# Maxima and cross shift of attention's first item, between the outputs of the last four projection batches

## The chip, the cores and the metric

One core of a Trainium2 chip runs the kernel. The metric is device time in microseconds of one execution; less is better. TensorE is called PE, VectorE DVE, ScalarE ACT in the profile's rows, GpSimd POOL and SyncE SP.

## What is computed

A gated cross-attention block and a mixture-of-experts block on x (8 x 512 x 256) with a context of 8 x 1601 x 128, all in fp32 accuracy. The change lies in the attention, whose reference is, cut to what matters:

```python
q, k, v = heads(x @ Wq + bq), heads(x @ Wk + bk), heads(x @ Wv + bv)
att = where(causal, einsum('bhqd,bhkd->bhqk', q, k) * scale, -inf)
y = einsum('bhqk,bhkd->bhqd', softmax(att), v)
qc, kc, vc = heads(x @ Wcq + bcq), heads(ctx @ Wck + bck), heads(ctx @ Wcv + bcv)
y = y + einsum('bhqk,bhkd->bhqd', softmax(einsum('bhqd,bhkd->bhqk', qc, kc) * scale), vc)
```

with 16 heads of 16 columns, x layer-normalised ahead of it.

## The kernel before, in words

Two stages matter. **The projection** (`stage_project`) goes through 8 batches. A batch has 23 outputs in PSUM (`outs`, numbered k): k 0 to 3 are the queries (self and cross, 512 columns), 4 and 5 the self keys, 6 and 7 the self values, 8 to 15 the cross keys (402 or 400 columns), 16 to 22 the cross values. fp32 accuracy comes from three matmuls on split operands (`mm3`: high and low parts). The outputs go through `NBANK` = 6 banks in turn. DVE evicts queries and values, ScalarE the keys (`split`, `rank`); SP writes each to DRAM (`q_rows`, `k_rows`, `v_items`; the semaphores `s_wr`), and loads the next x and context. Between outputs DVE also makes the next batch's layer norm (statistics ahead of k 1, normalisation ahead of k 4, which waits for a power that POOL computes from the variance), x's low part (ahead of k 9) and the context's low part (at the end); ScalarE makes the high parts, and PE transposes the next x ahead of k 8.

**Attention** (`stage_attend`) goes through 32 items, an item being 4 heads of one batch. For each, the rows of keys and queries are loaded from DRAM three times over into `kraw` and `qraw`, and split into a high and a low part by two passes (`split_rows`: a tensor_scalar, then a tensor_tensor; `split_keys` over 4,226 columns, `split_queries` over 2,048) on POOL. Then come the maxima: 32 tiles of cross keys (a pair of matmuls of 402 columns and a DVE reduction each), a join, and 8 tiles of own keys. PE transposes the maxima, DVE splits them (the shift), and SP writes them as further rows of Q, so that the scores come out with the maximum subtracted. Scores, exponentials (ScalarE) and weighted values follow. The order is written out by hand in the string `ORDER`: an item's scores (S) and values (A) are interleaved with the next item's maximum tiles (M), shifts (H) and outputs (O). Item 0's own tiles stand ahead of it, by the line `events = take(streams, "M" * NMX + "H" + "M" * (NM - NMX) + "SS")`.

Item 0's rows are loaded on ScalarE's queue in batches 5 and 6 (`body(B - 3, True, 0)`, `body(B - 2, True, 1)`; `load_rows`, L212 and L216) and split by POOL behind its last power. Item 1's are loaded by SP once attention has begun (`load(1)`, `load_queries(1)`), and split by POOL (`keys(1)`, `queries(1)`).

## Time and profile before

| | us |
|---|---|
| median of 3 runs | 2436.79 (2435.43 to 2436.82) |
| the profiled execution's own time | 2434.74 |
| its span, first to last instruction | 2433.0 |

The span begins with the projection, to about 190 us; attention follows to some 1,500 us, then the rest. Times in the rows are microseconds from the span's start. "Idle before" stands in square brackets, with what ended it. A queue's name with a q behind it (ACTq, SPq) is the issue of DMAs by that engine. The granted clock is the share of full speed that TensorE's clock had.

### The profile page before, as it was taken

Reading aid. Unit: us, or ns where it says so; the run is one execution under the profiler, and the core shown is the slowest. Engines: PE = TensorE matmul, PEld = TensorE weight load, DVE = VectorE, ACT = ScalarE, POOL = GpSimd, SP = SyncE. Lnnn points to the kernel's source line nnn. Section 1 sums busy time; section 2 is a strip of 40 time slices with the busy share of each in tenths; the row PEclk is TensorE's granted clock in tenths of the full one; section 3 lists DMA queues with packets and bytes.
Section 4 is the critical chain, followed back from the end, with each engine's and each line's share of the span. In section 5 each row is a group of like instructions: output and inputs, shape, how many; then the busy total and the mean of one; then the engine's idle time right before and its main releaser. Section 6 shows DMA issues by size and latency. Waiting matters only on the chain. (4 is left out here: it accounts for less than half of the span.)

```text
span 2433.0 us, 55819 instructions
## 1 busy us (share of the span) xinstructions
PE 2321.1 (95%) x20454; PEld 1487.2 (61%) x20454; DVE 1845.9 (76%) x3107; ACT 1556.6 (64%) x3328; POOL 1081.4 (44%) x663
## 2 busy tenths in 40 slices
PE   7997999999999999999999999898999989999996
PEld 7984444444444444444444444597888868878785
DVE  6768999999999999999999998386434644644647
ACT  3332888888888888888888888653344423433443
POOL 0225756564747464656555561115233252332514
PEclk9996999999999999999999999988999999999998
DMA  6998665545464546454554530552344323312623
GB/s 246 332 319 158 101 102 79 88 79 90 75 90 76 88 82 87 84 86 84 82 89 78 93 60 13 161 192 85 98 132 134 90 75 99 110 68 86 189 82 109
DMA packets 172466, 272.01 MB, mean 112 GB/s; under 512 B 48276, under 2 KB 115064, under 8 KB 170808
## 3 DMA queue, kind: packets, MB, share of 16 engines
q1 hardware_dynamic: 158856, 231.81, 42.7%
q0 software_dynamic: 12288, 33.57, 4.5%
q10 hardware_dynamic: 1072, 3.23, 0.6%
q8 instruction: 165, 2.70, 0.5%
q14 instruction: 85, 0.70, 0.1%
HBM read 165.20 MB, written 101.98 MB: 110 GB/s over the span
## 5 line engine op out<-in xcount | busy, mean ns | idle before, releaser
L867 ACT ACTIVATE at_P<-at_ST 128x512 f32<-128x512 f32 (+4 forms) x2176 | 1091.7, 558 | 234.6 <-PE at_ST L910 188.0
L820 DVE TENSOR_REDUCE f_part<-at_R 128x2 f32<-128x804 f32 x1024 | 953.1, 989 | 45.5 <-PE at_R L898 27.7
L925 PE MATMUL at_OP<-at_P,at_V 128*32 128x256 f32 x8192 | 621.7, 383 | 3.6 <-ACT at_O L875 0.8
L910 PE MATMUL at_ST<-at_Q,at_K 64*128 64x512 f32 (+4 forms) x1428 | 324.5, 428 | 1.2 <-ACT at_P L867 0.9
L925 PEld LDWEIGHTS at_OP<-at_P,at_V 128*32 128x32 f32 x8192 | 172.8, 108 | 249.0 <-ACT at_P L867 185.1
L808 POOL TENSOR_SCALAR_AFFINE_SELECT at_P<-at_P 128x512 f32<-128x512 f32 x128 | 81.6, 637 | 495.9 <-ACT at_P L867 495.9
L898 PE MATMUL at_R<-at_K,at_Q 64*128 64x402 f32 x1344 | 272.3, 401 | 2.0 <-POOL at_Q L116 2.0
L910 PEld LDWEIGHTS at_ST<-at_Q,at_K 64*128 64x128 f32 (+1 forms) x1428 | 155.1, 181 | 127.3 <-ACT at_P L867 114.0
L817 DVE TENSOR_REDUCE f_mx<-at_R 128x2 f32<-128x256 f32 (+3 forms) x256 | 204.5, 820 | 35.2 <-PE at_R L891 29.5
L1056 POOL DMA_INDIRECT sorted<-c_XR,c_IDX x128 | 127.9, 1000 | 227.2 <-DVE c_bcmp L1132 85.7
L1849 POOL DMA_INDIRECT ex_gb<-expert_rows,c_IDX x128 | 126.9, 992 | 227.8 <-DVE ex_ab L1906 133.6
L1906 DVE TENSOR_TENSOR ex_ab<-ex_bank,ex_sg 128x256 f32<-128x256 f32 x148 | 62.7, 423 | 217.3 <-ACT ex_sg L1989 186.1
L898 PEld LDWEIGHTS at_R<-at_K,at_Q 64*128 64x128 f32 x1344 | 126.0, 184 | 142.5 <-DVE f_part L820 105.5
L116 POOL TENSOR_TENSOR at_K<-f_kraw,at_K 128x4226 fp32r<-128x4226 f32 x21 | 194.1, 9244 | 1.7
L1989 ACT ACTIVATE ex_sg<-ex_bank 128x256 f32<-128x256 f32 x148 | 56.9, 385 | 191.1 <-PE ex_bank L100 169.3
L910 PE MATMUL at_ST<-f_Q,f_K 64*128 64x512 f32 (+4 forms) x748 | 170.1, 430 | 0.8 <-ACT at_P L867 0.5
L898 PE MATMUL at_R<-f_K,f_Q 64*128 64x402 f32 x704 | 151.0, 425 | 8.3 <-DVE f_part L820 6.7
L98 PE MATMUL ex_bank<-c_WH,ex_xbL 128*128 x296 | 143.2, 484 | 0.0
L898 PEld LDWEIGHTS at_R<-f_K,f_Q 64*128 64x128 f32 x704 | 68.7, 192 | 87.7 <-DVE f_part L820 70.0
L910 PEld LDWEIGHTS at_ST<-f_Q,f_K 64*128 64x128 f32 (+1 forms) x748 | 80.9, 183 | 64.8 <-ACT at_P L867 61.0
L100 PE MATMUL ex_bank<-c_WH,ex_xbH 128*128 x296 | 117.1, 396 | 0.0
L99 PE MATMUL ex_bank<-c_WL,ex_xbH 128*128 x296 | 116.9, 395 | 0.0
(252 smaller groups left out, 4524.0 us busy)
## 6 DMA issues: line engine op xcount, KB each, us to landing
f_kraw<-k_rows SPq DMA_DIRECT2D x372, 88.0 KB, 5.3
f_qraw<-q_rows SPq DMA_DIRECT2D x372, 64.0 KB, 2.8
expert_rows<-ex_rb SPq DMA_DIRECT2D x148, 128.0 KB
ex_xb<-sorted SPq DMA_DIRECT2D x72, 256.0 KB
v_items<-pj_vbuf SPq DMA_DIRECT2D x8, 2176.0 KB, 8.1
f_kraw<-k_rows SPq DMA_DIRECT2D x186, 88.1 KB, 5.7
k_rows<-pj_kpart SPq DMA_DIRECT2D x16, 800.5 KB, 4.2
sorted<-f_zero SPq DMA_DIRECT2D x74, 128.0 KB, 3.9
```

What stands on the lines that cost most here:

```text
L98: pe.matmul(out, wL, xH, start=start, stop=False)
L99: pe.matmul(out, wH, xL, start=False, stop=False)
L100: return pe.matmul(out, wH, xH, start=False, stop=stop)
L116: pool.tensor_tensor(out, raw, out.bitcast(F32), ALU.subtract).then_inc(s_lo, 1)
L817: dve.tensor_reduce(maxima(SELF)[:, :, p, q], buf[:, :, 0:(q + 1) * P], AX.X, ALU.max).then_inc(s_drain, 1)
L820: dve.tensor_reduce(part[:, :, p, q, c], buf[:, :, 0:XC], AX.X, ALU.max).then_inc(s_drain, 1)
L867: act.activation(Pt[(NKT * n + s) % NP][0:rows, h, c0:T], ST[(NST * n + s * G + h) % NB][0:rows, c0:T], ACT.Exp, scale=SCALE).then_inc(s_e ...
L898: ins = pe.matmul(buf[:, h, 0:XC], Q[u][r0:r0 + 64, CROSS, p, q * P:(q + 1) * P], K[u][r0:r0 + 64, p, at:at + XC], start=True, stop=True)
L910: pe.matmul(ST[t % NB][0:rows, c0:T], K[n % NU][half, p, keys], Q[n % NU][half, kind, p, c0:T], start=True, stop=True).then_inc(s_st, 1)
L925: ins = pe.matmul(OP[32 * h:32 * h + 2 * D, at], V[n % 2][0:rows, key_tile(s), h, :], Pt[(NKT * n + s) % NP][0:rows, h, at], start=s in (0 ...
L1056: pool.indirect_dma_start(XS[h], bass.IndirectOffsetOnAxis(ap=self.IDX[h][:, j, t:t + 1], axis=0), XR[:, h * self.HT + t, :], None).then_i ...
L1849: pool.indirect_dma_start(gb[n % NGB][j][:, :], None, RS[h], bass.IndirectOffsetOnAxis(ap=R.IDX[h][:, j, t:t + 1], axis=0)).then_inc(s_ga[ ...
```

## The change

- In batches 4 to 7 of the projection, behind the outputs k 1, 3, ... 19 (and k 21 in batch 7), PE computes one of 41 uses of a pair of banks R: item 0's 32 cross tiles, the transposes of the cross shift, the 8 own-key tiles (`fill`). DVE reduces it behind its own work for the same output (`drain`). The first waits until item 0's keys and queries are split.
- R takes two banks; the outputs have four (`NBANK` 6 to 4). ScalarE evicts the queries too.
- Item 0's rows are loaded in batch 2 (zeros and 18 DMAs, three ahead of each of the evictions k 0 to 5), item 1's in batch 5 in the same places. POOL splits item 0's keys and queries behind DVE's normalisation for batch 4, and the power for batch 5 comes behind that. `first.clear` and the masks are earlier.
- ScalarE issues the shift's four writes in batch 7 ahead of k 10.
- At the start of attention POOL splits item 1's queries, and DVE item 1's keys (two passes, `s_k1`); SP loads item 2's keys once DVE has read `kraw`. The memset of the second V waits for the projection's writes, that of the first doesn't.
- The tile's matmuls and reductions are moved unchanged into functions that both stages call. Tensors of attention are allocated in another order.

```diff
+SELF, CROSS = 0, 1
+XC = 402
+XOFF = [0, 400, 800, TC - XC]
+MTILES = [("x", p, q, c) for p in range(2) for q in range(QT) for c in range(4)]
+NMX = len(MTILES)
+MTILES += [("s", p, q) for p in range(2) for q in range(QT)]
+NM = len(MTILES)
...
+def max_products(pe, m, buf, Q, K, idm, mqm):
...
+def max_reduce(dve, m, buf, part, mx):
...
+def max_join(dve, part, mx):
...
+def shift_transposes(pe, kind, buf, mx, idf):
...
+        self.sh = [r_.sb(f"sh{k}", [G * QT, 2, P], F32R) for k in range(2)]
+        self.s_shd = [r_.sem(f"shd{k}") for k in range(2)]
...
-        NBANK = 6
+        NBANK = 4
         acc = [r_.ps(f"acc{i}", [P, T]) for i in range(NBANK)]
         tps = [r_.ps(f"tps{c}", [P, T]) for c in range(KC)]
+        R = r_.ps("R", [P, 2, T])
...
-        split = [k for k, o in enumerate(outs) if o[0] in "kc"]
+        split = [k for k, o in enumerate(outs) if o[0] in "qkc"]
...
-        plain = [k for k, o in enumerate(outs) if o[0] not in "kc"]
+        plain = [k for k, o in enumerate(outs) if o[0] not in "qkc"]
...
+        uses = [("max", m) for m in range(NMX)] + [("shift",)] + [("max", m) for m in range(NMX, NM)]
+        MB = B // 2
+        order = {(b, k): [] for b in range(MB, B) for k in range(NO)}
+        rest = list(enumerate(uses))
+        for b in range(MB, B):
+            for k in range(1, 20, 2):
+                order[b, k].append(rest.pop(0))
+        order[B - 1, NO - 2].append(rest.pop(0))
...
-                for n in range(4):
+                power(0)
+                power(1)
+                pool.wait_ge(s_xn, QT * 2 + 1)
+                first.clear(pool)
+                power(2)
+                power(3)
+                pool.wait_ge(s_xn, QT * 4 + 1)
+                const.masks(pool)
+                power(4)
+                pool.wait_ge(s_xn, QT * 5 + 1)
+                pool.wait_ge(first.s_ld, 16 * 6)
+                first.split_keys(pool, first.K, 1)
+                pool.wait_ge(first.s_qld, 16 * 14)
+                first.split_queries(pool, first.Q, 2)
+                for n in range(5, B):
                     power(n)
-                pool.wait_ge(s_xn, QT * 4 + 1)
-                first.clear(pool)
-                const.masks(pool)
-                for n in range(4, B):
-                    power(n)
-                pool.wait_ge(s_xn, QT * B + 1)
-                pool.wait_ge(first.s_ld, 16 * 6)
-                first.split_keys(pool, first.K, 0)
-                pool.wait_ge(first.s_qld, 16 * 14)
-                first.split_queries(pool, first.Q, 0)
...
+                def drain(i, use):
+                    dve.wait_ge(s_mf, i + 2)
+                    if use[0] == "max":
+                        max_reduce(dve, use[1], R, first.part, first.mx).then_inc(s_md, 1)
...
+                        for i, use in order[tiles, k] if tiles else ():
+                            drain(i, use)
...
-                        if early == 0 and rank[k] == 0:
+                        if item == 0 and rank[k] == 0:
                             first.load_zeros(act)
-                        if early is not None and rank[k] in (0, 3, 6):
-                            first.load_rows(act, early, rank[k] // 3, QS, KS)
+                        if item == 1 and rank[k] == 0:
+                            act.wait_ge(first.s_lo, 2)
+                        if item is not None and rank[k] < 6:
+                            first.load_rows(act, rank[k] % 2, rank[k] // 2, QS, KS, item)
+                        if shift and k == NSELF + 2:
+                            act.wait_ge(s_md, drained[uses.index(("shift",))] + 1)
+                            first.shift_rows(act, first.Q, CROSS)
...
-                with act.Fori(0, B - 3) as b:
+                with act.Fori(0, 2) as b:
                     body(b, True)
-                body(B - 3, True, 0)
-                body(B - 2, True, 1)
-                body(B - 1, False)
+                body(2, True, 0)
+                with act.Fori(3, 5) as b:
+                    body(b, True)
+                body(5, True, 1)
+                body(6, True)
                 first.load_values(act, VS)
+                body(B - 1, False, None, True)
...
+                def fill(i, use):
+                    pe.wait_ge(s_md, (drained[i - 1] if i else 0) + 1)
+                    if i == 0:
+                        pe.wait_ge(first.s_lo, 2)
...
+                        ins = max_products(pe, use[1], R, first.Q, first.K, const.idm, const.mqm)
+                    else:
+                        ins = shift_transposes(pe, CROSS, R, first.mx, idf)
+                    ins.then_inc(s_mf, 1)
...
                         ins.then_inc(s_out, 1)
+                        for i, use in order[tiles, k] if tiles else ():
+                            fill(i, use)
...
-        events = take(streams, "M" * NMX + "H" + "M" * (NM - NMX) + "SS")
+        take(streams, "M" * NM + "H")
+        events = take(streams, "SS")
...
-                    sp.wait_ge(first.s_lo, 2 * n - 1)
+                    sp.wait_ge(*((s_k1, 2) if n == 2 else (first.s_lo, keys_split(n - 1))))
...
                 batch_written(0)
-                load(1)
-                load_queries(1)
                 load_values(1)
-                shift_rows(0, CROSS)
                 load(2)
                 load_queries(2)
...
-                for n in WRITES:
-                    pool.wait_ge(first.s_wr[n], written(n, B))
-                for u in range(2):
-                    pool.memset(V[u][:, :, :, D:2 * D], 1.0).then_inc(s_one, 1)
+                pool.memset(V[0][:, :, :, D:2 * D], 1.0).then_inc(s_one, 1)
...
                 values(0)
-                pool.wait_ge(s_v, 1)
-                keys(1)
                 queries(1)
+                for n in WRITES:
+                    pool.wait_ge(first.s_wr[n], written(n, B))
+                pool.memset(V[1][:, :, :, D:2 * D], 1.0).then_inc(s_one, 1)
...
+                dve.wait_ge(first.s_ld, keys_in(1))
+                dve.tensor_scalar(K[1][:, :, 0:NK], first.kraw[:, :, 0:NK], first.low[:, 0:1], 1.0, ALU.mult, ALU.mult
+                                  ).then_inc(s_k1, 1)
+                dve.wait_ge(s_k1, 1)
+                dve.tensor_tensor(K[1][:, :, 0:NK], first.kraw[:, :, 0:NK], K[1][:, :, 0:NK].bitcast(F32), ALU.subtract
+                                  ).then_inc(s_k1, 1)
...
+                        if e[2] == 0 and n == 1:
+                            pe.wait_ge(s_k1, 2)
+                        ins = max_products(pe, e[2], buf, Q[n % NU], K[n % NU], idm, mqm)
```

On PE, the end of the second query output and the begin of the third in a batch (`pj_acc` is an output's bank, `pj_R` the pair R, `f_K` and `f_Q` item 0's split keys and queries); first before, then with the change in batch 4:

```order
L99 MATMUL pj_acc<-pj_xL,pj_wH 128x512
L100 MATMUL pj_acc<-pj_xH,pj_wH 128x512
L542 REGISTER_ALU
L98 MATMUL pj_acc<-pj_xH,pj_wL 128x512 [waits pj_fin]
L99 MATMUL pj_acc<-pj_xL,pj_wH 128x512
```

```order
L97 MATMUL pj_acc<-pj_xL,pj_wH 128x512
L98 MATMUL pj_acc<-pj_xH,pj_wH 128x512
L137 MATMUL pj_R<-f_K,f_Q 128x402 [waits f_lo,pj_md]
L137 MATMUL pj_R<-f_K,f_Q 128x402
L96 MATMUL pj_acc<-pj_xH,pj_wL 128x512 [waits pj_fin]
L97 MATMUL pj_acc<-pj_xL,pj_wH 128x512
```

The pair of a tile has come between, with a wait for POOL's split (`f_lo`) and for DVE's reduction of the tile before (`pj_md`).

On ScalarE, the begin of the batch that loads item 0's rows (`f_kraw`, `f_qraw` the rows as loaded); before, this is batch 5, with the change batch 2:

```order
L207 DMA f_qraw<-f_zero 16x2048
L212 DMA f_kraw<-k_rows 16x2x2113
L216 DMA f_qraw<-q_rows 16x2x512 x2
L497 ACTIVATE pj_kpart<-pj_acc,pj_bcol 128x512 [waits pj_out,f_wr_k0]
L497 ACTIVATE pj_kpart<-pj_acc,pj_bcol 128x512 [waits pj_out,f_wr_k1]
```

```order
L263 DMA f_qraw<-f_zero 16x2048
L275 DMA f_kraw<-k_rows 16x2x2113
L279 DMA f_qraw<-q_rows 16x2x512 x2
L593 ACTIVATE pj_qpart<-pj_acc,pj_bcol 128x512 [waits pj_out,f_wr_q0]
L275 DMA f_kraw<-k_rows 16x2x2113
L279 DMA f_qraw<-q_rows 16x2x512 x2
L593 ACTIVATE pj_qpart<-pj_acc,pj_bcol 128x512 [waits pj_out]
```

The first eviction behind the loads is now that of the first output, and three more DMAs stand ahead of each of the next five.

On PE, the begin of attention's scores (`at_ST`) of item 0 and of item 1's maxima (`at_R`); before, 88 rows of item 0's maxima stand between the branch into the stage and this:

```order
L910 MATMUL at_ST<-f_Q,f_K 128x512 [waits at_shd1]
L910 MATMUL at_ST<-f_Q,f_K 128x512 x2
L910 MATMUL at_ST<-f_Q,f_K 128x512 [waits at_ex]
L898 MATMUL at_R<-at_K,at_Q 128x402 [waits f_lo,at_drain]
L898 MATMUL at_R<-at_K,at_Q 128x402
```

```order
L982 UNCONDITIONAL_BRANCH [waits barrier_Pool_Activation_PE_DVE_SP_release]
L992 MATMUL at_ST<-f_Q,f_K 128x512 [waits f_shd1]
L992 MATMUL at_ST<-f_Q,f_K 128x512 x2
L992 MATMUL at_ST<-f_Q,f_K 128x512 [waits at_ex]
L137 MATMUL at_R<-at_K,at_Q 128x402 [waits at_k1,f_lo]
L137 MATMUL at_R<-at_K,at_Q 128x402
```

Item 0's scores are the stage's first work, and item 1's first tile waits for DVE's key split (`at_k1`) and POOL's query split (`f_lo`).

## Rows read from the trace of the kernel before

**Rows 1.** Windows: length, busy time (instructions) of each engine, granted clock, DMA share, GB/s.
```profile
100.44:121.42 20.98, 20.98 (x134) 19.57 (x132) 15.10 (x38) 8.39 (x13) 1.01 (x1) 1.00 0.87 323
121.42:144.10 22.68, 21.45 (x134) 19.53 (x133) 15.01 (x38) 8.39 (x13) 1.01 (x1) 1.00 0.95 269
144.10:169.46 25.36, 22.76 (x132) 20.84 (x131) 14.79 (x38) 8.47 (x13) 1.53 (x2) 0.93 1.00 335
...
189.50:232.80 43.30, 30.17 (x120) 13.55 (x118) 37.10 (x46) 2.08 (x4) 23.35 (x9) 0.54 0.85 151
```

**Rows 2.** Timeline of PE: start, duration, engine, line, operation, out<-in, count [idle before].
```profile
191.37 0.64 PE L898 MATMUL at_R<-f_K,f_Q 64*128 64x402 f32 x4 [1.64 <-PEq L291]
...
193.81 0.70 PE L898 MATMUL at_R<-f_K,f_Q 64*128 64x402 f32 x2 [0.20 <-DVE f_part L820]
...
232.84 0.70 PE L898 MATMUL at_R<-at_K,at_Q 64*128 64x402 f32 x2 [1.96 <-POOL at_Q L116]
```

**Rows 3.** Timeline of DVE: value evictions, item 0's maxima, maxima inside attention.
```profile
185.85 4.65 DVE L438 TENSOR_TENSOR pj_vbuf<-pj_acc,pj_bvrow 128x256 f32<-128x256 f32 x13 [3.26 <-PE pj_acc L100]
191.85 28.96 DVE L820 TENSOR_REDUCE f_part<-at_R 128x2 f32<-128x804 f32 x32 [1.35 <-PE at_R L898]
...
251.11 11.28 DVE L820 TENSOR_REDUCE f_part<-at_R 128x2 f32<-128x804 f32 x12 [0.31 <-PE at_R L898]
```

**Rows 4.** Timeline of POOL, 172 to 268 us.
```profile
172.85 10.80 POOL L116 TENSOR_TENSOR f_K<-f_kraw,f_K 128x4226 fp32r<-128x4226 f32 x1
...
198.94 1.95 POOL L781 MEMSET at_V<- 128x1088 f32 x2 [8.53 <-DMA v_items<-pj_vbuf]
200.84 1.09 POOL L763 COPY at_V<-f_vraw 128x1088 f32<-128x1088 f32 x1
...
216.91 9.12 POOL L116 TENSOR_TENSOR at_K<-f_kraw,at_K 128x4226 fp32r<-128x4226 f32 x1
226.12 1.98 POOL L114 TENSOR_SCALAR at_Q<-f_qraw,f_low 128x2048 fp32r<-128x2048 f32 x1
228.18 4.52 POOL L116 TENSOR_TENSOR at_Q<-f_qraw,at_Q 128x2048 fp32r<-128x2048 f32 x1
...
242.56 3.80 POOL L114 TENSOR_SCALAR at_K<-f_kraw,f_low 128x4226 fp32r<-128x4226 f32 x1 [8.70 <-DMA f_kraw<-k_rows]
...
267.65 0.64 POOL L808 TENSOR_SCALAR_AFFINE_SELECT at_P<-at_P 128x512 f32<-128x512 f32 x1 [5.22 <-ACT at_P L867]
```

**Rows 5.** Timeline of DVE: context remainder (twice) and normalisation.
```profile
145.86 1.83 DVE L404 TENSOR_TENSOR pj_ctxL<-pj_ctxr,pj_ctxH 128x1602 fp32r<-128x1602 f32 x1 [0.94 <-ACT pj_ctxH L479]
...
152.31 1.38 DVE L394 TENSOR_SCALAR pj_xn<-pj_xin,pj_st,pj_rstd 128x256 f32<-128x256 f32 x4
...
171.33 3.12 DVE L404 TENSOR_TENSOR pj_ctxL<-pj_ctxr,pj_ctxH 128x1602 fp32r<-128x1602 f32 x1 [0.94 <-ACT pj_ctxH L479]
```

**Rows 6.** Timeline of ScalarE and its DMA queue: cross key evictions of batch 3, batch 5's begin.
```profile
92.14 4.47 ACT L497 ACTIVATE pj_kpart<-pj_acc,pj_bcol 128x402 f32<-128x402 f32 x8
...
123.32 1.79 ACTq L212 DMA_DIRECT2D f_kraw<-k_rows  x1
125.47 3.30 ACTq L216 DMA_DIRECT2D f_qraw<-q_rows  x2
128.87 0.69 ACT L497 ACTIVATE pj_kpart<-pj_acc,pj_bcol 128x512 f32<-128x512 f32 x1 [5.70 <-PE pj_acc L100]
```

**Rows 7.** View of the tensor v_items in the projection: the value writes' time to landing.
```profile
DMA to landing us min/median/max: 4.6/7.8/14.9
```

**Rows 8.** Timeline of PE: third output of batch 5, a maximum pair and its successor.
```profile
124.15 0.39 PE L98 MATMUL pj_acc<-pj_xH,pj_wL 128*128 128x512 f32 x1
...
250.62 0.45 PE L898 MATMUL at_R<-at_K,at_Q 64*128 64x402 f32 x2
250.91 0.40 PE L910 MATMUL at_ST<-f_Q,f_K 64*128 64x512 f32 x2
```

**Rows 9.** Timeline of SP's DMA queue: loads of item 2's keys.
```profile
226.05 8.26 SPq L680 DMA_DIRECT2D f_kraw<-k_rows  x18
```

More of the change, by code:

```diff
@@ L288, in writes @@
             return [k for k, o in enumerate(outs) if o[0] in "qkc" and o[3] == tag]
+        uses = [("max", m) for m in range(NMX)] + [("shift",)] + [("max", m) for m in range(NMX, NM)]
[6 more added lines that the diff above has]
+        order[B - 1, NO - 2].append(rest.pop(0))
+        assert not rest
+        drained, done = [], 0
+        for use in uses:
+            done += 2 if use in (("max", NMX - 1), ("shift",)) else 1
+            drained.append(done)
         r_.prime({s_fin.name: NPL, s_h.name: NSP})
@@ L452, in _ @@
                 ctx_low(0)
-                with dve.Fori(0, B - 1) as b:
+                with dve.Fori(0, MB) as b:
                     body(b, True)
-                body(B - 1, False)
+                for b in range(MB, B):
+                    body(b, b + 1 < B, b)
             @block.scalar
@@ L479, in ctx_high, with body @@
                     act.activation(ctxH[:, :], ctxr[:, :], ACT.Copy).then_inc(s_ctxH, 1)
-                def body(b, more, early=None):
+                def body(b, more, item=None, shift=False):
                     seen = set()
@@ L840, in output @@
                     t = buf[:, :, 0:T // 2].rearrange("p h (r e) -> p h r e", e=2 * D)
+                    if n == 0 and kind == CROSS:
+                        for w in WRITES:
+                            dve.wait_ge(first.s_wr[w], written(w, B))
                     dve.reciprocal(den[:, kind], t[:, :, :, D]).then_inc(s_rc, 1)
```

217 lines of the change are left out of this document (108 added, 109 removed).

## The prediction

> **What bounds the kernel now.** I went from stretches to engines to single waits. The windows by batch [rows 1] come first: in batch 4 of the projection PE is busy 20.98 of 20.98 us at the full clock, so each batch costs what PE does. Batches 5 and 6 take 22.68 and 25.36 us for the same work; in them ScalarE issues the loads of item 0's rows, and their DMA shares are 0.95 and 1.00 against 0.87. The last window shows the start of attention: 43.30 us with PE busy 30.17 of them at a mean granted clock of 0.54, near the lower of its two levels (1.2 GHz), while DVE is busy 37.10. There the bound is DVE, and PE's rows say how [rows 2]: each pair of maximum matmuls (0.70 us) is followed by 0.20 us that DVE ends, one tile every 0.90 us. DVE's own rows are 32 reductions in 28.96 us, after the last evictions of the projection [rows 3]. The start ends at 232.84, when PE takes up item 1's first maximum tile after 1.96 us that POOL ends; from 191.37 that is **41.47 us**. Behind it attention runs in a steady rhythm that the change leaves alone. So two numbers decide: how much sooner after the projection item 1's first maximum tile comes, and how much longer the projection becomes.
>
> **What is saved at the start.** The 40 maximum tiles, the join and the cross shift leave, and SP's 30 row loads of item 1 and its 4 shift writes too. What stays ahead of item 1's first maximum tile is the split of item 1's keys and queries, whose rows are now there already. POOL does one V memset (half of 1.95), the V copy (1.09) and the query split (1.98 and 4.52): 8.6 us, with gaps some 8.8 [rows 4]. The key split goes to DVE, which the trace of before does not show at this size. Its first pass is bounded by POOL's 3.80 for the same pass below and by DVE's normalisation at 1.38 for 4 x 256 elements above (1.35 ns each, 5.7 for 4,226); either ends before POOL's chain and costs nothing as long as that chain is its cover. The second pass reads two SBUF tensors; at the 1.83 us for 1,602 elements of the context remainder it takes 4.8 us [rows 5].
>
> Can it run beside POOL? The same context remainder took 3.12 us once, from 171.33 [rows 5]. It stood still until POOL began its next pass at 172.85, about 1.4 us, and then ran about 1.7; and that POOL pass took 10.80 us instead of 9.12, longer by the same 1.7 [rows 4]. The Trainium skill ("SBUF — State Buffer", section "Who interferes with whom") says that a VectorE instruction with two SBUF inputs and a GpSimd instruction that reads SBUF exclude each other for their whole length, whichever starts first; by that rule, the trace agrees, DVE's second pass stands behind POOL's 4.52 us query pass. If the two rather shared bandwidth in the ratio 3.12 to 1.83, it would end at about 12.5 us instead of 13.6. I take turns from the row: 8.8 + 4.8 and a semaphore, so the first maximum tile comes 14.0 us after the start; bounds 9.2 (full overlap) and 16 (every pass of both engines in turn). **Saved: 41.5 - 14.0 = 27.5 us** (25.5 to 32.3).
>
> **What the projection pays.**
> - Item 0's loads leave batches 5 and 6: 22.68 + 25.36 - 2 x 20.98 = **-6.1** [rows 1].
> - The same loads in batch 2, all 20 DMAs ahead of the first six evictions on ScalarE's queue. In batch 5 of before the first key load took 1.79 us to issue and the next two 3.30, so the first eviction behind them came at 128.87, 7.45 us after the batch began [rows 1, 6]. Then it was the fifth output; now it is the first, and with four banks PE's fifth output waits for its end at 8.1, against 5.5 at four outputs of 1.37 (the third began at 124.15, 2.73 after the batch) [rows 8]. After that, three issues a rank keep near PE's pace if they fall to half a microsecond each. The value write of the batch before, whose landing lies between 4.6 and 14.9 us [rows 7], must land before DVE may evict the value outputs; that adds 1 to 2. I take **+4.5**; bounds 0 and 9 (the 6.1 that the loads cost before, half as much again for being in one batch).
> - POOL's split now stands between batches 3 and 4, and the first tile waits for all of it. It starts when DVE has normalised for batch 4, in batch 6 of before at 152.31 + 1.38, 9.6 us after the batch began, now about 8.6 without the q evictions on DVE [rows 1, 5]. It lasts 3.80 + 9.12 + 1.98 + 4.52, 19.6 with gaps, up to 1.7 more for the context remainder that it must let by [rows 4]. So it ends some 29 us after batch 3 began; PE is at the first tile after 20.98 + 2.73 = 23.7 [rows 8]. **+5.5**, bounds 3 and 8. Gaps lower PE's clock: batch 6, in which PE stood still, had 0.93 of it over 22.76 us of busy time [rows 1], 1.6 us; for two gaps that the loads don't hide already I put **+1.2**.
> - 41 uses on PE. At the full clock the next matmul starts 0.29 us after a maximum pair (250.62 to 250.91) [rows 8]: **+11.9**; bounds 8 and 14.
> - Waits for the one pair of banks R. A tile's cycle is 0.49 us from the pair's start to DVE's, 0.94 of reduction (11.28 for 12) and 0.20 back to PE [rows 2, 3, 8], 1.63; between two tiles stand two outputs, in the cross part at ScalarE's pace of 0.56 each [rows 6], 1.41 with the pair. That is 0.2 too little four times a batch; DVE's 1.3 us of x remainders ahead of one of them adds 0.6; and the 13 value evictions already fill DVE (4.65 us) [rows 3], so two tiles among them push it 1.9 us behind, more than the banks hide by 1.2. **+10.4** for four batches at 2.6; bounds 3 and 18.
> - Item 1's loads in batch 5, in front of the same six evictions, but with 3 to 4 us of tile time to cover them: **+3**, bounds 0 and 6.
> - The last own-key tile is reduced behind PE's last outputs, so the stage closes later: **+1.0**.
>
> q evictions on ScalarE, 4 x 0.69, are free: ScalarE is busy 8.39 us of a batch [rows 1]. The sum is 31.4 us.
>
> **One thing more behind the start.** SP's load of item 2 now waits for DVE's second pass; before, it was issued at 226.05, 6.8 us ahead of item 1's first tile [rows 9]. POOL's next key split followed 16.5 us after it, and POOL then had 5.22 us of rest before the first mask of 267.65 [rows 4]. Now that split comes about 6.5 us later against the tile, so the mask is late by 1.3; **+0.3** on PE.
>
> 31.4 + 0.3 - 27.5 = +4.2. On the profiled execution's 2434.74 us that is 2438.9; against the median of 2436.79, which lies 2.05 above it, **2441.0 us**.
>
> **The rivals.** What a measurement of this kernel can tell from no change is about 0.2%, 4.9 us.
> - *Forecast: the gain is paid back in the projection*, +4.2, inside 0.2%. For it: every term has a row. Chance 0.41 for a time within 4.9 us either way.
> - *ScalarE's queue becomes the bound of batches 2 and 5.* If issues stay at 1.65 us, as the first two query loads did [rows 6], and don't fall to half a microsecond once the value write is through, 15 issues cost 18 us more in each; after the room of four banks and, in batch 5, the tiles, PE loses some 6 more in batch 2 and 5 more in batch 5: +15, **2452**. It decides from about 1 us an issue. Against it: SP issued 18 key loads in 8.26 us [rows 9]. With the milder form, a value write that lands as late as 14.9 us in three batches, slower has 0.39.
> - *The turns are not taken and the tiles fit.* POOL and DVE overlap fully at the start (9.2 instead of 14.0: -4.8), and the waits for R fall to 4: -6.4. Then -7.0, **2430**. Against it: the 3.12 and 10.80 us rows. Chance of faster 0.20.
>
> By the Trainium skill ("VectorE: DVE Perf Modes", section "Mode 2×_2P") an fp32 tensor_scalar between SBUF tensors may make two results a cycle, some 2.2 us for the key pass as an estimate; DVE's normalisation row doesn't show it, and no number above would change, since the pass is covered.
>
> **How the numbers follow.** The likeliest case by itself spans 2436 to 2446. Down to the third case and up towards the second, with 1 in 10 left out on either side, the range is 2430 to 2451. Chances: faster 0.20, same 0.41, slower 0.39.
>
> **What would show it.** Right: batch 2 takes 24 to 27 us, batches 6 and 7 26 to 27, the first tile waits on POOL's query split, attention starts 30 to 33 us later than at 191.37, and item 1's first maximum tile comes 14 us after the start, with DVE's second pass behind POOL's. Wrong: a first tile that finds the split done; batch 7 under 24 us; or a first maximum tile within 10 us of the start.

## The result, and the profile after

The changed kernel takes 2460.06 us (median of 9 runs, 2454.46 to 2462.48) against 2437.46 for the kernel before (10 runs): **ratio 1.0084, 95% interval 1.0070 to 1.0098**, slower by 22.6 us between the medians. The forecast was 2441.0 and the range 2430 to 2451, so the time lies outside it. The profiled execution took 2465.68, its span is 2464.0.

Three marks place the loss. Attention starts at 235.53 instead of 191.37 (+44.2; forecast +31.4). Item 1's first maximum tile comes 15.0 us after that instead of 41.5 (-26.5; forecast -27.5). GpSimd's last sum of attention starts at 1571.13 instead of 1553.26: **+17.9**, all of it there since item 1's first tile (+17.7). What lies behind attention is the same code; it took 879.7 us in the profile before, 892.9 in this one and 879.3 to 888.3 in those of the experiments below. I take its 13 us for spread; no run shows that, and 4.7 of the 22.6 stay without a cause.

The windows of the changed kernel by batch (2 to 7, then attention up to item 1's first tile), with the columns of [rows 1]:

```profile
58.80:85.98 27.18, 23.23 (x133) 20.03 (x132) 12.52 (x34) 10.53 (x17) 3.88 (x11) 0.94 0.95 237
85.98:116.10 30.12, 24.26 (x134) 22.17 (x132) 12.46 (x34) 11.28 (x17) 17.99 (x5) 0.89 0.94 325
116.10:144.55 28.45, 27.06 (x153) 21.01 (x152) 22.45 (x44) 11.53 (x18) 3.65 (x2) 1.00 0.65 239
144.55:178.45 33.90, 29.12 (x151) 22.59 (x152) 21.45 (x44) 11.12 (x18) 1.01 (x1) 0.90 1.00 270
178.45:206.09 27.64, 27.10 (x152) 21.06 (x152) 21.81 (x44) 11.14 (x18) 1.01 (x1) 1.00 0.62 230
206.09:235.53 29.44, 27.27 (x177) 21.21 (x178) 17.75 (x34) 9.60 (x16) 0.04 (x1) 1.00 0.53 205
235.53:250.54 15.01, 1.19 (x4) 0.45 (x4) 8.50 (x2) 2.07 (x4) 14.87 (x4) 0.57 0.88 236
```

Batch 1, with four banks and ScalarE evicting the queries, takes 21.00: those two edits are free there. Batch 6 holds tiles and nothing else new: 27.64, so tiles cost 6.7 a batch. Batches 2, 3 and 5 are the surprise: 6.2 and 9.1 over 20.98, and 6.3 over batch 6. In batch 3 TensorE's program is that of before, but the DMA share is 0.94 instead of 0.87 and the clock 0.89. Timeline of PE, the waits that make these batches long:

```profile
67.21 0.79 PE L96 MATMUL pj_acc<-pj_xH,pj_wL 128*128 128x512 f32 x1 [2.75 <-ACT pj_qpart L593]
71.33 0.50 PE L96 MATMUL pj_acc<-pj_xH,pj_wL 128*128 128x512 f32 x1 [1.20 <-ACT pj_qpart L593]
98.81 1.09 PE L623 MATMUL pj_tps<-c_idf,pj_xn 128*128 128x128 f32 x8 [1.57 <-DVE pj_xn L478]
105.29 0.70 PE L96 MATMUL pj_acc<-pj_ctxH,pj_cL 128*128 128x400 f32 x1 [4.28 <-DVE pj_vbuf L526]
164.53 0.70 PE L137 MATMUL pj_R<-f_K,f_Q 64*128 64x402 f32 x2 [4.39 <-DVE f_part L151]
250.54 0.70 PE L137 MATMUL at_R<-at_K,at_Q 64*128 64x402 f32 x2 [13.37 <-POOL at_Q L169]
```

In batch 2 it waits for ScalarE's evictions; in 3 and 5 for DVE, and DVE's own timeline says for what:

```profile
93.91 1.41 DVE L466 BATCH_NORM_STATS2 pj_st<-pj_xin 128x6 f32<-128x256 f32 x4 [4.24 <-DMA pj_xin<-in_x]
104.48 1.42 DVE L526 TENSOR_TENSOR pj_vbuf<-pj_acc,pj_bvrow 128x256 f32<-128x256 f32 x4 [5.73 <-DMA v_items<-pj_vbuf]
162.16 1.42 DVE L526 TENSOR_TENSOR pj_vbuf<-pj_acc,pj_bvrow 128x256 f32<-128x256 f32 x4 [6.54 <-DMA v_items<-pj_vbuf]
235.53 3.18 DVE L945 TENSOR_SCALAR at_K<-f_kraw,f_low 128x4226 fp32r<-128x4226 f32 x1 [0.87 <-PEq L371]
238.75 5.32 DVE L948 TENSOR_TENSOR at_K<-f_kraw,at_K 128x4226 fp32r<-128x4226 f32 x1
```

The next x, and twice the write of the last batch's values, had not landed: DVE may not overwrite `vbuf` before. The view of the DMA queues over batch 3 gives the value write's time to landing, where 7.8 was the median before [rows 7]; over 59.5 to 100 us it gives what the row loads (q10, ScalarE's queue) took of all 16 DMA engines (packets, MB, share):

```profile
v_items<-pj_vbuf SPq DMA_DIRECT2D x1, 2176.0 KB, 17.4
```

```profile
q10 hardware_dynamic: 928, 2.67, 35.5%
```

35.5% of 40.5 us are **14.4 us of all DMA engines** for one item's rows. A batch of 20.98 us at a share of 0.87 leaves 2.7. ScalarE's timeline in batch 2 shows the other half: four of the first five row loads are slow to issue (1.79, 1.83 each for two, 2.49), and by 72 us an issue takes 0.4.

```profile
60.87 1.79 ACTq L275 DMA_DIRECT2D f_kraw<-k_rows  x1
62.70 3.66 ACTq L279 DMA_DIRECT2D f_qraw<-q_rows  x2
66.47 0.69 ACT L593 ACTIVATE pj_qpart<-pj_acc,pj_bcol 128x512 f32<-128x512 f32 x1 [5.92 <-issue]
66.48 2.49 ACTq L275 DMA_DIRECT2D f_kraw<-k_rows  x1
...
72.26 0.36 ACTq L275 DMA_DIRECT2D f_kraw<-k_rows  x1
```

Timeline of GpSimd: the end of item 0's split, and the start of attention.

```profile
114.10 4.63 POOL L169 TENSOR_TENSOR f_Q<-f_qraw,f_Q 128x2048 fp32r<-128x2048 f32 x1
...
235.49 1.01 POOL L883 MEMSET at_V<- 128x1088 f32 x1 [50.38 <-POOLq L371]
236.44 3.21 POOL L868 COPY at_V<-f_vraw 128x1088 f32<-128x1088 f32 x1
239.65 6.26 POOL L167 TENSOR_SCALAR at_Q<-f_qraw,f_low 128x2048 fp32r<-128x2048 f32 x1
246.00 4.49 POOL L169 TENSOR_TENSOR at_Q<-f_qraw,at_Q 128x2048 fp32r<-128x2048 f32 x1
```

The split ends at 118.73, when PE is about to reach the first tile (119.0): there is hardly a wait, since batch 3 is 9 us late itself. At the start the two engines take turns, pass by pass. GpSimd's copy, 1.09 us by itself [rows 4], ends 0.94 us after DVE's first pass (238.71). Its query pass, 1.98 by itself, ends 1.84 after DVE's second (244.07). DVE's second pass in turn ends 4.42 us after that copy. The first turn was GpSimd's: its memset began 0.04 us ahead of DVE's first pass and ended 2.2 us ahead of that pass's end. That DVE stood for the memset too fits these times, but no run has this pass without it. Laid end to end the turns make the 15.0 us, and TensorE waits for GpSimd, not DVE.

### The profile page after: what moved, and what is told of

Read it like the earlier page. It is cut to its first block and busy times, and to the rows that moved or that the text cites. A ratio compares the mean times of both kernels' runs of the same rounds, so it can differ in the third digit from the quotient of the medians.

```text
span 2464.0 us, 55654 instructions
## 1 busy us (share of the span) xinstructions
PE 2335.3 (95%) x20454; PEld 1492.0 (61%) x20454; DVE 1834.9 (74%) x3077; ACT 1577.2 (64%) x3360; POOL 1069.8 (43%) x661
## 5 line engine op out<-in xcount | busy, mean ns | idle before, releaser
L151 DVE TENSOR_REDUCE f_part<-at_R 128x2 f32<-128x804 f32 x992 | 924.2, 990 | 48.1 <-PE at_R L137 30.1
L149 DVE TENSOR_REDUCE f_mx<-at_R 128x2 f32<-128x256 f32 x248 | 198.1, 820 | 33.7 <-PE at_R L130 28.1
L169 POOL TENSOR_TENSOR at_K<-f_kraw,at_K 128x4226 fp32r<-128x4226 f32 x20 | 185.0, 9250 | 1.7
L137 PE MATMUL at_R<-f_K,f_Q 64*128 64x402 f32 x640 | 129.4, 400 | 0.0
L96 PE MATMUL ex_bank<-ex_xH,c_WL 128*128 128x512 f32 x256 | 108.8, 425 | 18.8 <-DVE ex_xL L1945 15.5
```

The lines of the kernel that those rows point to most:

```text
L96: pe.matmul(out, wL, xH, start=start, stop=False)
L137: ins = pe.matmul(buf[:, h, 0:XC], Q[r0:r0 + 64, CROSS, p, q * P:(q + 1) * P], K[r0:r0 + 64, p, at:at + XC], start=True, stop=True)
L149: return dve.tensor_reduce(maxima_of(mx, SELF)[:, :, p, q], buf[:, :, 0:(q + 1) * P], AX.X, ALU.max)
L151: return dve.tensor_reduce(part[:, :, p, q, c], buf[:, :, 0:XC], AX.X, ALU.max)
L169: pool.tensor_tensor(out, raw, out.bitcast(F32), ALU.subtract).then_inc(s_lo, 1)
```

## The experiments

"Attention starts" and "ends" are the marks of the profile. Ratios are against the kernel before on the same chip.

| run | ratio (95% interval), or time | starts | ends |
|---|---|---|---|
| before | 1 | 191.37 | 1553.3 |
| after | 1.0084 (1.0070 to 1.0098) | 235.53 | 1571.1 |
| e1_thin_rows | 2450.6 (one run) | 229.09 | 1565.5 |
| e2_item1_b7 | 1.0057 (1.0039 to 1.0075) | 240.18 | 1576.6 |
| e3_tail_loads | 1.0035 (1.0015 to 1.0056) | 232.78 | 1571.5 |
| e4_no_tiles | 2439.5 (one run) | 218.71 | 1553.7 |
| e5_half_reduce | 2452.6 (one run) | 232.63 | 1568.6 |
| e6_before_spare | 1.0006 (0.9993 to 1.0020) | 191.94 | 1553.6 |
| e7_q1_early | 2462.5 (one run) | 241.18 | 1581.0 |
| e8_mid_loads | 1.0038 (1.0023 to 1.0054) | 226.26 | 1562.6 |
| e9_all_early | 1.0049 (1.0032 to 1.0066) | 222.65 | 1560.3 |
| e10_item2_early | 1.0013 (0.9999 to 1.0028) | 225.58 | 1560.9 |
| e11_item2_keys | 1.0014 (0.9997 to 1.0031) | 225.77 | 1555.9 |
| e12_idle_loads | 0.9998 (0.9983 to 1.0012) | 222.21 | 1555.2 |
| e13_keys_first | **0.9961 (0.9944 to 0.9978)** | 222.70 | 1545.6 |

**e1: fewer bytes, as many issues.**

```diff
-        eng.dma_start(self.kraw[rows, :, 0:NK], KS.rearrange("(i p h d) c -> i h d p c", i=NI, p=2, h=2)[n, h]
+        eng.dma_start(self.kraw[rows, :, 0:NK // 16], KS.rearrange("(i p h d) c -> i h d p c", i=NI, p=2, h=2)[n, h, :, :, 0:NK // 16]
...
-            eng.dma_start(self.qraw[rows, kind], q[n, h, kind]).then_inc(self.s_qld, 16)
+            eng.dma_start(self.qraw[rows, kind, :, 0:T // 16], q[n, h, kind, :, :, 0:T // 16]).then_inc(self.s_qld, 16)
```

> The changed kernel with all row loads of items 0 and 1 in their places and numbers, but each carries a sixteenth of its columns (the rest of the two tiles is filled by GpSimd beforehand, so the results of items 0 and 1 are not the reference's). Theory D (the DMA engines are full, 0.87 of a batch without any row load, so the loads' bytes make x's load and the value write land late): batches 2 and 3 together fall from 57.3 us to 43 to 47, batch 5 from 33.9 to about 28, and attention starts near 216 instead of 235.5. Theory A (ScalarE's issues, which stand ahead of its evictions, are what costs): the number of issues is the same, so batch 2 stays near 27 and batch 5 near 34.

Windows of batches 2, 3 and 4:

```profile
59.59:87.37 27.78, 24.20 (x134) 21.26 (x132) 12.53 (x34) 11.06 (x17) 3.91 (x11) 0.88 0.78 259
87.37:108.44 21.07, 21.07 (x134) 19.54 (x132) 12.57 (x34) 11.04 (x17) 13.45 (x3) 1.00 0.88 322
108.44:144.49 36.05, 29.66 (x154) 22.76 (x152) 25.10 (x44) 11.55 (x18) 9.71 (x4) 0.91 0.52 189
```

Each theory holds for its own batch. Batch 2 stays at 27.8: it pays for issues, which are as slow with a sixteenth of the bytes (1.80, 1.74 each for two, 2.11 for the first four). Batch 3 falls to 21.07 and batch 5 to 27.46: they pay for bytes, which keep the value write from landing (7.8 us in batch 3 here). And batch 4 rises to 36.05, since now the first tile does stand for GpSimd's split (6.01 us of idle PE ahead of it): that price had been hidden under batch 3's. So attention starts at 229.09 only, not near 216.

**e2: item 1's loads in batch 7**, where no x and no context is loaded.

```diff
-                with act.Fori(3, 5) as b:
+                with act.Fori(3, 7) as b:
                     body(b, True)
-                body(5, True, 1)
-                body(6, True)
                 first.load_values(act, VS)
-                body(B - 1, False, None, True)
+                body(B - 1, False, 1, True)
```

> The changed kernel with item 1's row loads in batch 7 instead of 5, ahead of the same six evictions. Batch 7 loads no x and no context (DMA share 0.53). Theory D: batch 5 falls from 33.9 to 27.5 to 28.5 and batch 7 rises by 0 to 4 only, attention starts 2 to 6 us sooner. Theory A: batch 7 takes over what batch 5 loses, about 6 us, and attention starts at the same time as before within 1 us.

Neither theory's number came. Batch 5 falls to 27.35, but batch 7 takes 39.54, 10 us more than in the changed kernel, at a DMA share of 0.76. DVE's timeline there:

```profile
221.08 1.42 DVE L526 TENSOR_TENSOR pj_vbuf<-pj_acc,pj_bvrow 128x256 f32<-128x256 f32 x4 [9.94 <-DMA v_items<-pj_vbuf]
```

Room in the batch as a whole did not help loads that were issued at its begin, beside the value write that the value outputs wait for.

**e3: behind the last eviction of a batch**, in halves (item 0 in batches 1 and 2, item 1 in 5 and 6).

```diff
-                        if item is not None and rank[k] < 6:
-                            first.load_rows(act, rank[k] % 2, rank[k] // 2, QS, KS, item)
...
+                    if item is not None:
+                        for j in range(3 * half, 3 * half + 3):
+                            first.load_rows(act, j % 2, j // 2, QS, KS, item)
                     if more:
                         ctx_high(b + 1)
```

> The changed kernel with the row loads behind ScalarE's last eviction of a batch (where it idles some 6 us), half an item a time: item 0's in batches 1 and 2, item 1's in batches 5 and 6. Theory D: less is asked of the DMA engines in any one batch and nothing stands ahead of the value write at its start, so batches 1 to 3 together cost 2 to 8 us over 63 (changed kernel: 15.3), batches 5 and 6 together 55 to 58 (61.5); attention starts 9 to 17 us sooner. Theory A: the same gain in batch 2 (6), and none in batches 3 and 5, so attention starts some 6 us sooner.

Attention starts 2.8 us sooner, less than either theory said. Batch 1 takes 21.01, but its nine loads are issued until 67.9, 8.7 us into batch 2, beside the value write: 2.87 us for two and 1.51 for one. Batch 2 takes 28.69 and batch 3 25.78. Batches 5 and 6 take 27.35 and 27.63, free; behind the second half batch 7 takes 34.62, where DVE waits 4.74 us for the value write.

**e4: no tiles in the projection.**

```diff
-        uses = [("max", m) for m in range(NMX)] + [("shift",)] + [("max", m) for m in range(NMX, NM)]
+        uses = [("shift",)]
...
+        order[B - 1, 1].append(rest.pop(0))
```

> The changed kernel with item 0's 40 maximum tiles and their reductions left out (its maxima stay 0; only the shift's transposes remain), to show the projection with the loads alone. If a tile costs TensorE what it was forecast at (0.29 us and the waits for R, 5.6 a batch), batches 4, 6 and 7 fall to 20.98, 20.98 and 20.3, by 6.7 to 7.5 each. Batches 2 and 3 stay at 27.2 and 30.1. Batch 5 shows what item 1's loads cost without tiles beside them: by theory D 26 to 28 us, with the value outputs waiting for the value write; by theory A ScalarE's evictions, no longer covered by tiles, cost it some 6 us ahead of the value outputs, as in batch 2.

Windows of batches 4 to 7:

```profile
116.67:137.79 21.12, 21.12 (x133) 19.58 (x132) 13.47 (x34) 11.12 (x17) 3.86 (x2) 1.00 0.87 322
137.79:164.63 26.84, 23.25 (x134) 20.76 (x132) 12.35 (x34) 11.20 (x17) 1.01 (x1) 0.94 0.98 224
164.63:192.77 28.14, 23.09 (x132) 21.19 (x132) 12.41 (x34) 11.20 (x17) 1.01 (x1) 0.88 0.92 337
192.77:218.71 25.94, 22.55 (x127) 20.14 (x126) 9.44 (x23) 9.81 (x16) 0.04 (x1) 0.93 0.61 233
```

Batch 4 falls by 7.3 as expected, but the four together by 119.4 - 102.0 = 17.4 only: without tiles, batches 5 and 6 stay 5.9 and 7.2 us above 20.98. With tiles item 1's loads cost 6.3 in all; that the longer batches give the DMA engines time fits this. Batch 7 stays at 25.94, where TensorE stands 1.76 us for a key eviction behind the shift's four issues, which the prediction's sum has no term for. Loads alone, without one tile, start attention 27.3 us later than the kernel before.

**e5: half the reduction.**

```diff
-                        max_reduce(dve, use[1], R, first.part, first.mx).then_inc(s_md, 1)
+                        max_reduce(dve, use[1], R, first.part, first.mx, 201).then_inc(s_md, 1)
```

> The changed kernel with the reduction of each cross tile in the projection over 201 of its 402 columns (half of the maximum is left out), some 0.55 us instead of 1.00. Theory R (the one pair of banks R: reduction 1.00, 0.19 back to TensorE, 0.49 to the next reduction make the cycle of 1.68 us among the cross keys): the cycle falls to TensorE's own 1.41 (1.12 for two outputs and 0.29 for the pair), batches 6 and 7 fall by 2 to 3 us. Theory P (a pair costs TensorE 0.56 whatever DVE does, since its weights and those of the output behind it are no longer loaded under the matmul before): the cycle stays at 1.6 to 1.7 and the batches fall by less than 1 us.

PE's timeline among the cross keys, and DVE's:

```profile
193.51 0.45 PE L137 MATMUL pj_R<-f_K,f_Q 64*128 64x402 f32 x2
193.89 0.45 PE L96 MATMUL pj_acc<-pj_ctxH,pj_cL 128*128 128x402 f32 x1
194.18 0.35 PE L97 MATMUL pj_acc<-pj_ctxL,pj_cH 128*128 128x402 f32 x1
...
195.20 0.45 PE L137 MATMUL pj_R<-f_K,f_Q 64*128 64x402 f32 x2
```

```profile
194.00 0.58 DVE L151 TENSOR_REDUCE f_part<-pj_R 128x2 f32<-128x402 f32 x1 [1.09 <-PE pj_R L137]
```

The cycle is 1.69 with a reduction of 0.58, 1.68 with one of 1.00, and batch 6 takes 27.20: theory P's price, 0.56 a use over the two outputs' 1.12, twice the 0.29 of [rows 8]. A pair holds TensorE for 0.38 us (193.51 to 193.89), the first matmul behind it 0.29 where others take 0.18, and the last one ahead of it 0.27. The timeline of TensorE's weight loads (PEld) at the same place:

```profile
193.51 0.19 PEld L137 LDWEIGHTS pj_R<-f_K,f_Q 64*128 64x128 f32 x2 [0.26 <-issue]
193.89 0.19 PEld L96 LDWEIGHTS pj_acc<-pj_ctxH,pj_cL 128*128 128x128 f32 x1 [0.19 <-ACT pj_kpart L593]
```

Between the matmuls of outputs a weight load begins some 0.18 us ahead of its matmul, while another runs (the load at 193.06 for the matmul at 193.24). The pair's load and the next output's begin only with their own matmuls, after 0.26 and 0.19 us in which nothing was loaded. The Trainium skill ("TensorE: Matmul & The Clock Gate", section "Step-by-step: what each phase is for") says that a weight load is pulled ahead of running matmuls where the row groups don't conflict, or where it goes to the background weight buffer. A pair uses halves of 64 rows between outputs of 128; that the row groups are what holds the loads back is not shown by any run here.

**e6: the one spare semaphore, in the kernel before.**

```diff
-        eng.sem_inc(self.spare[id(eng)], 1)
+        eng.sem_inc(self.spare, 1)
...
+        Res.spare = r_.sem("spare")
```

> The kernel before with that part of the change alone by which all engines' empty semaphore steps count on one spare semaphore, instead of one for each engine and stage. If it is free, the time is the kernel before's within 0.2 per cent. If the 4 to 13 us by which the part behind attention was longer in the changed kernel's profile (893 against 880 us) come from it, the time is 0.2 to 0.5 per cent above, all of it behind attention's end.

Free within 0.2%: the ratio is 1.0006 (0.9993 to 1.0020).

**e7: item 1's queries split in the projection.**

```diff
+                pool.wait_ge(first.s_qld, 16 * 26)
+                first.split_queries(pool, first.Q1, 3)
...
                 values(0)
-                queries(1)
```

> The changed kernel with item 1's queries split by GpSimd behind its last power in the projection, into a tile of its own, instead of at the start of attention. If the two engines take turns at the start (DVE's 3.18 and 5.32 us went first, GpSimd's 1.97 and 1.09 us passes stood for the rest of 6.26 and 3.21), the first maximum tile of item 1 comes 8.7 to 10 us after the start instead of 15.0: DVE's two passes, and at most GpSimd's memset and V copy in turn. If GpSimd's passes were slow for another reason (the row loads and the first scores in flight), DVE's second pass ends no sooner than before either, GpSimd's copy takes about 3 us again though nothing of DVE follows it, and the split in the projection takes over 8 us instead of 6.6.

The first tile comes after 8.68 us, as turns said: DVE's passes take 3.18 and 5.32 as before, the split 6.6 in the projection, and GpSimd's copy 3.21 again, ending 0.9 after DVE's first pass. But attention ends 9.9 us later than in the changed kernel. Of these 5.7 were there at its start; batches 5 and 6 take 35.2 and 31.0 instead of 33.9 and 27.6, and no run says why. PE's timeline in attention:

```profile
249.86 0.70 PE L137 MATMUL at_R<-at_K,f_Q 64*128 64x402 f32 x2 [6.44 <-DVE at_K L950]
...
297.84 0.80 PE L994 MATMUL at_ST<-f_Q,at_K 64*128 64x512 f32 x2 [7.09 <-DMA f_Q<-f_sh]
```

Item 1's scores wait 7.09 us for its shift write, a wait that the changed kernel does not have. SyncE issues that write behind item 3's key loads, which wait for GpSimd's split of item 2's keys, whose load begins only when DVE has read `kraw`.

**e8: the loads in halves, in the middle of a batch.**

```diff
+                MID = (9, 12, 15)
...
+                        if item is not None and k in MID:
...
+                            first.load_rows(act, half, MID.index(k), QS, KS, item)
```

> The changed kernel with the row loads in halves of nine in the middle of a batch, three ahead of each of the evictions k 9, 12 and 15, where the value write of the batch has landed and the next one has not begun: item 0's in batches 1 and 2, item 1's in 5 and 6. Theory V (what costs is the meeting of the row loads with the value write at the begin of a batch: issues are slow while it is under way, whatever they carry, and it lands 9 us late): batches 1 to 3 together fall from 78.3 to 64 to 68 us, batches 5 and 6 from 61.5 to 55 to 57; then the first tile stands 6 us or more for GpSimd's split and batch 4 takes 33 to 36 (as with thin rows). Attention starts at 220 to 226. Theory D (a batch has only 2.7 us of the DMA engines free, wherever the loads stand): batches 1 to 3 stay over 71, since 13 us of row loads go into 8 free ones.

Windows of batches 1 to 6:

```profile
37.18:65.48 28.30, 23.85 (x134) 22.02 (x132) 12.57 (x34) 11.01 (x17) 1.02 (x1) 0.88 0.93 259
65.48:87.12 21.64, 21.43 (x133) 19.54 (x132) 12.57 (x34) 10.83 (x17) 3.90 (x11) 1.00 1.02 317
87.12:109.75 22.63, 21.46 (x134) 19.41 (x132) 12.38 (x34) 11.12 (x17) 14.90 (x4) 1.00 1.01 377
109.75:141.79 32.04, 28.66 (x154) 22.19 (x152) 25.69 (x44) 11.55 (x18) 6.79 (x3) 0.95 0.62 222
141.79:169.15 27.36, 27.00 (x151) 21.05 (x152) 21.66 (x44) 11.02 (x18) 1.01 (x1) 1.00 0.95 265
169.15:196.81 27.66, 27.11 (x152) 21.05 (x152) 21.80 (x44) 11.14 (x18) 1.01 (x1) 1.00 0.96 272
```

In batches 5 and 6 nine loads each are free (27.4 and 27.7 against 27.64): tiles make the batch longer, and the value write is past. Batches 1 to 3 take 72.6, 9.6 over three times 20.98: theory D's number. Three times 18.3 us of the batches' own DMA time and 14.4 of row loads are 69.3, more than 62.9 of TensorE's, and the DMA share is 0.93 to 1.02. But 7.3 of the 9.6 lie in batch 1, and there TensorE stands for an eviction of ScalarE behind a key load that is slow to issue, although the value write, issued at 38.28 and landing after 7.8 us, is through. Timelines of PE and of ScalarE's queue:

```profile
56.54 0.70 PE L96 MATMUL pj_acc<-pj_ctxH,pj_cL 128*128 128x400 f32 x1 [4.45 <-ACT pj_kpart L595]
```

```profile
51.91 2.98 ACTq L275 DMA_DIRECT2D f_kraw<-k_rows  x1
```

With a sixteenth of the bytes (e1) the three batches took 69.9, by a wait of the same kind. So a sum above 69 does not tell full DMA engines from slow issues, and for the early batches the choice stays open.

**e9 and e10: nothing of item 1 left to the start.** e9 also begins the tiles behind k 7 of batch 4 and lets GpSimd split item 1's keys and queries behind its last power; e10 loads item 2's rows in batch 7.

```diff
+            for k in range(7 if b == MB else 1, NO - 1, 2):
...
+                first.split_keys(pool, first.K1, 3)
+                first.split_queries(pool, first.Q1, 4)
```

and in e10, in SyncE's last batch,

```diff
+                        if tag == "c0" and not more:
+                            sp.wait_ge(first.s_lo, 3)
+                            first.load_keys(sp, KS, 2)
+                        if tag == "c1" and not more:
+                            sp.wait_ge(first.s_lo, 4)
+                            first.load_queries(sp, QS, 2)
```

> As e8, and: the tiles begin behind k 7 of batch 4 (and one more behind k 21 of each batch), so that GpSimd's split of item 0 is through before them, and GpSimd splits item 1's keys and queries too in the projection, behind its last power, so that nothing of item 1 is left to the start of attention. If the terms add up (V for the loads, the first tile's wait gone, the start's 15 us gone): batch 4 takes 26 to 28 us, attention starts at 217 to 222, item 1's first tile comes within 2 us of it, 9 to 14 us ahead of the kernel before, and the time is 0.3 to 0.6 per cent below that of the kernel before. If the loads cost as much in the middle of a batch (D), it is within 0.3 per cent of it.

> As e9, and: SyncE issues item 2's row loads in batch 7 as soon as GpSimd has split item 1's (keys ahead of the last key write, queries behind it) instead of in attention; item 0's first half is loaded ahead of k 12, 14 and 15 of batch 1 without standing for that batch's value write, its zeros last. Theory C (what e7 and e9 gained ahead of attention was given back there because item 2's rows were loaded no sooner: load, GpSimd's split and the masks and SyncE's shift writes behind it are a chain of their own): item 2's key split starts at 8 to 12 us after the start of attention instead of 23, no wait of TensorE for a shift write over 1 us is left, batch 1 falls by 4 to 6 us, attention ends 8 to 14 us before the kernel before's 1553.3, and the time is 0.3 to 0.6 per cent below it. Rival (attention's own pace is what took the gain back, its scores and masks can't follow sooner): attention still ends within 3 us of where e9's ended, 1560, less the 5 of batch 1, and the time is no better than the kernel before's.

Batch 4 takes 25.6 and item 1's first tile comes 1.2 us after the start in both, 9.0 and 6.1 us ahead of [rows 2]; yet attention ends 7.1 and 7.6 us *later* than before, and neither kernel is faster. Each time a member of item 2's chain is late: in e9 its key split starts 23 us after the start, since the load is only issued there; in e10 22 us after, since GpSimd's memset of the second V, ahead of it, waits for the value write. e10's batch 1 fell by 2.0 only, and its batches 1 to 3 together took 75.1 against e9's 73.0: in batch 3 TensorE stands 4.45 us for DVE, which waits for the value write.

**e11, e12 and e13: the same chain, link by link.** e11 loads item 2's keys in batch 7 and puts K2 where no write is waited for; e12 issues item 0's loads where ScalarE idles; e13 puts the key split ahead of item 1's V copy. A line or two of each, in this order:

```diff
-                for n in WRITES:
+                for n in ("q0", "q1"):
                     pool.wait_ge(first.s_wr[n], written(n, B))
...
+                        if k == NSELF and item == 0:
...
+                            for r in range(3 if half else 1):
+                                first.load_rows(act, half, r, QS, KS, 0)
...
+                    if n == 0:
+                        keys(2)
                     if n + 1 < NI:
                         values(n + 1)
-                    if n + 2 < NI:
+                    if n and n + 2 < NI:
                         keys(n + 2)
```

> As e9, and: SyncE issues item 2's key loads in batch 7, once GpSimd has split item 1's (its queries at the start of attention), and the tiles of attention lie so that K2 and Q2 share no memory with the value write's source; GpSimd's memset of the second V then waits for the query writes alone. (In e10 that memset stood 17.7 us for the value write, ahead of item 2's key split.) Theory C (item 2's load, split, masks and shift writes are a chain that gave the gain back): item 2's key split starts 8 to 12 us after attention's start, TensorE's waits of 5.6 us for a shift write and 3.6 us ahead of the values are gone, attention ends at 1540 to 1548 instead of e9's 1560.3, and the time is 0.2 to 0.5 per cent below the kernel before's. Rival (attention's own pace takes it back): attention ends at 1555 or later and the time is not below the kernel before's.

> As e11, with item 0's row loads where ScalarE is idle: the zeros behind its last eviction of batch 0; in batch 1 three ahead of the high part of the next x (ahead of k 8) and six behind the last eviction; in batch 2 all nine ahead of the high part of the next x. Theory V (position counts: ScalarE's evictions no longer wait for issues, and the loads are past when the next value write begins): batches 1 to 3 together fall from e9's 73 to 64 to 68 us. Theory D (the DMA engines' time counts: 13 to 14 us of row loads into the 2.7 us that each of three batches leaves): they stay at 69 or more, and only where PE waits changes.

> As e12, with GpSimd's split of item 2's keys ahead of its copy of item 1's values (in e12 that copy stood 15.2 us for the load of the values, which lies behind the value write, and the key split behind it). Theory C (the chain of item 2's rows took the start's gain back): the key split starts 2 to 4 us after attention's start instead of 19.2, the wait of 7.6 us for item 1's cross shift write (which SyncE issues behind item 3's key loads, which wait for that split) goes, attention ends at 1545 to 1551 instead of 1555.2, and the time is 0.15 to 0.4 per cent below the kernel before's. Rival (attention's own pace): the wait goes but another one of 5 us or more takes its place, attention ends at 1553 or later.

In e11 and e12 the next member is late: GpSimd's copy of item 1's values waits for their load, and the key split stands behind it. Both kernels are no faster than before. GpSimd's timeline of e12, then of e13:

```profile
240.35 1.09 POOL L887 COPY at_V<-at_vraw 128x1088 f32<-128x1088 f32 x1 [15.19 <-DMA at_vraw<-v_items]
241.42 3.80 POOL L167 TENSOR_SCALAR at_K<-f_kraw,f_low 128x4226 fp32r<-128x4226 f32 x1
```

```profile
229.56 3.80 POOL L167 TENSOR_SCALAR at_K<-f_kraw,f_low 128x4226 fp32r<-128x4226 f32 x1 [3.91 <-DMA f_kraw<-k_rows]
```

With that split 11.9 us sooner (6.9 us after the start, not the 2 to 4 expected) e12's wait of 7.58 us for the shift write is gone from PE's timeline, attention ends at 1545.6, 9.6 sooner than in e12 with nearly the same start, and the kernel is **0.4% faster than before**. So the chain took the gain back, not attention's pace. Batches 1 to 3 take 71.6 in e12 and 72.0 in e13, in theory D's range again. The waits are ScalarE's again, though: in e13 TensorE stands 1.95 us in batch 2 and, by its timeline, 3.09 in batch 1 for an eviction behind a key load that took 5.71 us to issue, while batch 3 takes 21.24.

```profile
55.18 0.45 PE L96 MATMUL pj_acc<-pj_ctxH,pj_cL 128*128 128x402 f32 x1 [3.09 <-ACT pj_kpart L609]
```

## Why the prediction was wrong

- **The step that failed** is "the same loads in batch 2", +4.5 with bounds 0 and 9. The loads cost 15.3 in batches 2 and 3. I priced the issues ahead of the evictions in batch 2 (there 6.2), let the value write add 1 to 2, and let it all end with the batch. I did not hold the loads' DMA time, 14.4 us, against what a batch leaves free, 2.7 us by the 0.87 of [rows 1]. The backlog went into batch 3 (9.1; e1 removes it with the bytes). Item 1's loads in batch 5, +3, are the same error: they cost 6.3, 33.90 against 27.64, and e1 removes that too. So is the clock, +1.2: PE's busy time grew by 2.3 and 3.3 us over 20.98 in batches 2 and 3, inside the 15.3. For the three terms 8.7 was forecast, and 21.6 measured.
- The first tile's wait, +5.5, was right as a mechanism and showed in e1 (6.01 idle, batch 4 longer by 7.6); in the changed kernel the loads' delay stood in its place (batch 4 0.8 over batch 6), so that the tile found the split done, the first sign of being wrong that the prediction names.
- Tiles, 11.9 + 10.4: 22.3 forecast, some 27 measured (6.7 a batch, and 0.9 more in the last, where +1.0 stood for the stage's end). The size came near by luck, since the reason was wrong: hardly a wait for R (PE idles 0.54 us in batch 6), but 0.56 of TensorE a use (e5), 5.6 of a batch's 6.7.
- The -6.1 of batches 5 and 6: their loads did leave, but batch 5 took on item 1's.
- The start: 15.0 for 14.0. The turns came, but in another order, DVE's second pass ahead of GpSimd's query passes; and DVE's first pass took part too, which I had taken as covered. The Trainium skill ("SBUF — State Buffer", section "Who interferes with whom") says that a tensor_scalar in a two-port mode locks GpSimd out as well; the trace agrees, with the copy of 3.21 us for 1.09 beside that pass.
- The late mask, +0.3: attention grew by 0.2 between item 1's first tile and its end. The chain behind it, invisible in this small term, decided as soon as the start got shorter (e7 to e13).
- The rival of ScalarE's queue (2452) came nearest. Its own form did not come: issues did fall to half a microsecond by 72 us. Its milder form, a value write late in three batches, is what happened, worse: 14.2, 17.4 and 16.5 us to landing in batches 2, 3 and 5.

## What to carry over

Before moving loads under a stage, hold their time on the DMA engines (share times window) against what the stage leaves free, and look which transfer that the compute waits for is under way at that point; a delay of DMA is paid where the compute next waits for a late transfer: for batch 5's loads in that batch, for most of batch 2's in the next. Work placed between matmuls cost TensorE here twice what it costs in its steady rhythm elsewhere, 0.56 us against 0.29. A gain at the head of a pipelined stage is kept only if the chain that feeds its next items starts sooner too; follow that chain's queues link by link.

## What the runs showed of the hardware

- An issue on ScalarE's queue took 0.32 to 0.48 us where the loads stood apart (batches 5 and 6 of e8, e9 and e13) and 1.8 to 2.5 at the begin of batch 2 beside the value write, with nearly the same times for a sixteenth of the bytes. The value write alone does not decide: beside batch 5's of the changed kernel an issue took 0.3 to 1.2 us, and in e3 two that stood behind four others at the end of batch 5, with no value write under way, took 2.53 together.
- In batch 1 the first key load took 2.8 to 5.7 us to issue in e8 to e13. Inside each of these issues one packet of an instruction queue (q14) moves, in e8 between 52.5 and 53.0; whether ScalarE stood for it no run shows.
- One item's rows, 2.67 MB, cost all DMA engines 14.4 us, some 185 GB/s, while batch 4 of the kernel before, without row loads, moves 323 GB/s at a share of 0.87.
